# Slots of routed rows: the two kinds of transposes put side by side, the up products three slots ahead

### What does this kernel compute?

```python
logits = xf @ gate_w                      # xf: 4096 tokens x 512, E = 8 experts, H = 256
top_logits, top_idx = jax.lax.top_k(logits, 2)
...
h = gelu(jnp.einsum('nd,edh->neh', xf, w1) + b1)
out_e = jnp.einsum('neh,ehd->ned', h, w2) + b2
routed = jnp.einsum('ne,ned->nd', gates, out_e)
shared = gelu(xf @ shared_w1 + shared_b1) @ shared_w2 + shared_b2
x = x + gb * (routed + shared)
```

### What does the change do?

Transposes of rows are issued four slots ahead, up products three slots ahead, and the transposes of gelu values directly behind those of rows. ScalarE's and VectorE's orders follow; on VectorE the up result moves to the end of the turn. The two last weight pieces are prepared in turns 0 and 2.

```diff
--- before.py
+++ after.py
@@ -364,7 +364,7 @@
 
         S_TURNS = ((1, 1), (1, 2), (1, 3), (2, 1), (2, 3), (3, 0), (3, 2), (3, 3), (4, 2), (4, 3), (5, 0), (5, 2))
 
-        A_TURNS, R_TURNS = (25, 28, 29, 30), (1, 3)
+        A_TURNS, R_TURNS = (25, 28, 29, 30), (0, 2)
 
         def norm_bank(u):
             return b_x if u < LAST else bank[6]
@@ -1085,22 +1085,24 @@
             for t in range(NT):
                 if t == LAST:
                     pe.wait_ge(n2.tab_ok, 1)
-                    at_e = [expert(j) for j in range(3)]
+                    at_e = [expert(j) for j in range(4)]
                 shared_tile(t)
             slot_up(0, at_e[0])
             slot_rows(2)
             slot_up(1, at_e[1])
+            slot_rows(3)
             slot_turn(0)
+            slot_up(2, at_e[2])
             for j in range(NSLOT):
-                if j + 3 < NSLOT:
-                    slot_rows(j + 3)
-                if j + 2 < NSLOT:
-                    slot_up(j + 2, at_e[j + 2])
+                if j + 4 < NSLOT:
+                    slot_rows(j + 4)
                 if j + 1 < NSLOT:
                     slot_turn(j + 1)
+                if j + 3 < NSLOT:
+                    slot_up(j + 3, at_e[j + 3])
                 slot_down(j, at_e[j])
-                if j + 3 < NSLOT:
-                    at_e.append(expert(j + 3))
+                if j + 4 < NSLOT:
+                    at_e.append(expert(j + 4))
 
         @block.scalar
         def _(act):
@@ -1431,16 +1433,18 @@
             slot_gelu(0)
             slot_x(2)
             slot_gelu(1)
+            slot_x(3)
             slot_g(0)
+            slot_gelu(2)
             for j in range(NSLOT):
                 if j in R_TURNS:
                     piece_hi(R0 + 14 + R_TURNS.index(j))
-                if j + 3 < NSLOT:
-                    slot_x(j + 3)
+                if j + 4 < NSLOT:
+                    slot_x(j + 4)
                 if j + 1 < NSLOT:
                     slot_g(j + 1)
-                if j + 2 < NSLOT:
-                    slot_gelu(j + 2)
+                if j + 3 < NSLOT:
+                    slot_gelu(j + 3)
 
         @block.vector
         def _(dve):
@@ -2133,7 +2137,7 @@
 
 
             dve.wait_ge(b_in, 32)
-            e_0, e_1 = expert(0), expert(1)
+            e_0, e_1, e_2 = expert(0), expert(1), expert(2)
             dve.wait_ge(ffn["s"].dn, NB_S * NT)
             last_shared(0)
             last_shared(1)
@@ -2143,23 +2147,26 @@
             last_shared(3)
             slot_u(1, e_1)
             dve.wait_ge(r_in, 16 * (3 * NT - 1))
+            slot_x(3)
             last_residual(0)
             slot_g(0)
-            for g in range(1, NSUB):
+            last_residual(1)
+            slot_u(2, e_2)
+            for g in range(2, NSUB):
                 last_residual(g)
             for j in range(NSLOT):
-                e_next = expert(j + 2) if j + 2 < NSLOT else None
+                e_next = expert(j + 3) if j + 3 < NSLOT else None
                 if j >= 1:
                     slot_o(j - 1)
-                if j + 3 < NSLOT:
-                    slot_x(j + 3)
-                if j + 2 < NSLOT:
-                    slot_u(j + 2, e_next)
+                if j + 4 < NSLOT:
+                    slot_x(j + 4)
                 if j + 1 < NSLOT:
                     slot_g(j + 1)
                 if j in R_TURNS:
                     piece_lo(R0 + 14 + R_TURNS.index(j))
                 slot_gain(j)
+                if j + 3 < NSLOT:
+                    slot_u(j + 3, e_next)
             slot_o(NSLOT - 1)
```

### What did one profiled run look like?

The page is one execution under the profiler, slowest core; times in us unless marked ns, Lnnn a source line. Parts: engine busy times, 40 slices in busy tenths (PEclk is TensorE's granted clock), DMA queues, the critical chain, the costliest instruction groups (busy, mean ns, idle before and its releaser), DMA issues.

```text
span 1894.1 us, 26095 instructions
## 1 busy us (share of the span) xinstructions
PE 1863.3 (98%) x8839; PEld 1530.8 (81%) x8839; DVE 1284.0 (68%) x2663; ACT 656.1 (35%) x1322; POOL 285.9 (15%) x254
## 2 busy tenths in 40 slices
PE   9999999999999999999999999999999979999998
PEld 5888888888888888888888888878887868788886
DVE  6999899865555654556366466466477655699997
ACT  4777776521221111123112222212223322334443
POOL 0000000000000000000001011011020230388884
PEclk9999999999999999999999999999999989999999
DMA  5213212520220111025012432422346985688886
GB/s 196 79 56 110 56 34 85 167 99 13 89 89 18 61 67 49 19 87 180 34 67 78 125 69 79 146 69 78 124 106 225 279 222 207 190 160 154 155 152 95
DMA packets 89228, 206.92 MB, mean 109 GB/s; under 512 B 9803, under 2 KB 26476, under 8 KB 82138
## 3 DMA queue, kind: packets, MB, share of 16 engines
q1 hardware_dynamic: 65530, 144.73, 23.4%
q0 software_dynamic: 23568, 60.51, 15.2%
HBM read 127.13 MB, written 80.51 MB: 110 GB/s over the span
## 4 chain that ended last, share of the span: by engine, by line
PE 82%; POOL 8%; issue 3%; DVE 3%; DMA 3%; ACT 0%; SPq 0%; POOLq 0%; DVEq 0%; ACTq 0%
PE bank L728 13%; PE bank L730 13%; PE bank L729 13%; PE bank L733 12%; PE bank L735 12%; PE bank L734 12%; POOL out L692 5%; POOL rows_t L682 3%; DMA out<-o_t,ids_t 1%; DMA xs<-columns 1%; PE bank L908 1%; PE bank L804 1%; PE bank L750 1%; PE bank L763 1%; PE bank L793 1%
## 5 line engine op out<-in xcount | busy, mean ns | idle before, releaser
L728 PE MATMUL bank<-x_hi,w_blk 128*128 128x512 f32 x1024 | 402.4, 393 | 2.4 <-DVE s_t L1695 1.4
L730 PE MATMUL bank<-x_hi,w_blk 128*128 128x512 f32 x1024 | 398.8, 389 | 0.0
L729 PE MATMUL bank<-x_lo,w_blk 128*128 128x512 f32 x1024 | 398.4, 389 | 0.0
L1695 DVE TENSOR_TENSOR s_t<-act_t,bank 128x512 f32<-128x512 f32 x128 | 87.9, 687 | 263.9 <-PE bank L730 263.6
L1293 ACT ACTIVATE s_hi<-s_t 128x512 fp32r<-128x512 f32 x128 | 80.9, 632 | 431.8 <-DVE s_t L1695 431.8
L728 PEld LDWEIGHTS bank<-x_hi,w_blk 128*128 128x128 f32 x1024 | 192.3, 188 | 41.5 <-DVE s_t L1695 1.5
L730 PEld LDWEIGHTS bank<-x_hi,w_blk 128*128 128x128 f32 x1024 | 192.2, 188 | 40.5
L729 PEld LDWEIGHTS bank<-x_lo,w_blk 128*128 128x128 f32 x1024 | 192.3, 188 | 38.7
L733 PE MATMUL bank<-w_blk,s_hi 128*128 128x512 f32 x512 | 200.0, 391 | 0.0
L735 PE MATMUL bank<-w_blk,s_lo 128*128 128x512 f32 x512 | 199.5, 390 | 0.0
L734 PE MATMUL bank<-w_blk,s_hi 128*128 128x512 f32 x512 | 199.3, 389 | 0.0
(11 more groups left out here) (288 smaller groups left out, 3442.1 us busy)
## 6 DMA issues: line engine op xcount, KB each, us to landing
x_t<-y_scratch SPq DMA_DIRECT2D x16, 1024.0 KB, 5.1
residual<-r_t SPq DMA_DIRECT2D x16, 1024.0 KB, 4.4
columns<-hT SPq DMA_DIRECT2D x16, 1024.0 KB, 6.9
xs<-columns SPq DMA_DIRECT2D x16, 1024.0 KB, 8.4
r_t<-residual SPq DMA_DIRECT2D x15, 1024.0 KB, 5.8
raw<-w_swi POOLq DMA_DIRECT2D x16, 768.0 KB, 4.5
y_scratch<-y_t SPq DMA_DIRECT2D x32, 256.0 KB, 2.6
r_t<-x_tok SPq DMA_DIRECT2D x8, 1024.0 KB, 5.5
```

The costliest lines, as they stand in the source:

```text
L728: nc.tensor.matmul(dst, w[:, 0, col:col + P], rhs_hi, start=start, stop=False)
L729: nc.tensor.matmul(dst, w[:, 0, col:col + P], rhs_lo, start=False, stop=False)
L730: return nc.tensor.matmul(dst, w[:, 1, col:col + P], rhs_hi, start=False, stop=stop)
L1695: nc.vector.tensor_tensor(s_t[:, s % 2, :], act_t[:, s % 2, :], bank[4 + (2 * s + 1) % 3][:, :], ALU.mult).then_inc(f.s_ok, 1)
```

### How long did it take before?

| | before |
|---|---|
| median of 3 runs | 1893.62 us (1891.68 to 1897.67) |
| profiled execution | 1895.92 us, its span 1894.1 us |
| TensorE busy | 1863.3 us (98%) |
| VectorE busy | 1284.0 us (68%) |
| ScalarE busy | 656.1 us (35%) |
| GpSimd busy | 285.9 us (15%) |

### Faster or slower?

The kernel needs nearly the same time, 0.29% more.

| | before | after |
|---|---|---|
| median of 12 runs each | 1893.62 us | 1898.47 us |
| ratio after / before, 95% interval | | 1.0029 (1.0022 to 1.0037) |
| profiled execution | 1895.92 us, span 1894.1 us | 1898.58 us, span 1896.8 us |
| TensorE busy | 1863.3 us (98%) | 1865.8 us (98%) |
| VectorE busy | 1284.0 us (68%) | 1278.7 us (67%) |

A forecast was written before the change was run, and what follows sets the result against it. It took TensorE, at 3.44 us a slot, as the bound. The loop's 3 us over 67 slots, mostly taken up by 2 us of slack, and a start of give or take 1 us summed to +1 us: 1895 us, between 1890.5 and 1902.

The forecast's parts named there:

- the sum: Over the whole kernel: loop excess 3 us, mostly taken up by 2 us of slack, start give or take 1 us: +1 us.
- TensorE sets the pace with 3.44 us a slot, and together the transposes cost what they cost apart.: Slots from 1660 us on: TensorE busy throughout, keeps 3.44 us a slot; six transposes together again cost 0.66 us.
- The new order closes a loop of about 3.5 us.: VectorE and ScalarE in each slot: 2.42 us plus 0.99 us of work, 3.41 us, with hand-offs about 3.5 us.
- the excess, 0.05 us a slot: The loop over TensorE's pace in each slot: some 0.05 us, 3 us over 67 slots.
- 2 us of slack: Up product stands about 2 us behind the xT_lo it needs, which takes up most of the loop's 3 us.
- The start may give or take 1 us.: Start of the slots, where TensorE idled about 3 us in all before: may give or take 1 us.
- The end keeps its last scatters.: End of the kernel: keeps its last scatters, with no time added in the sum.
- was not the bound, as said: GpSimd in the slots: gather and scatter took 3.20 us while behind; it only stretches its gather now.

### Why was the prediction right, and where its sum was too small?

The prediction said 1895 us, within 0.3% of before, in a range of 1890.5 to 1902. The time was 1898.47 us, a ratio of 1.0029 (1.0022 to 1.0037) to before: inside the range and within 0.3%, but with a real loss of 4.85 us where the sum had 1 us. The interval of the ratio crosses 0.3%, so that the time fell within it owes something to luck.

**Main cause.** The kernel lost 4.85 us because VectorE takes the up result as its last work of a turn. That closes a loop without slack: VectorE's xT_lo, gT_lo, gains and up result, then ScalarE's gelu, then its next xT_hi, then xT_lo again, 3.46 us in the trace; and it lays bare 0.33 us of a register load on VectorE, which makes VectorE's own turn 3.46 us as well. TensorE needed 3.45 us a slot before. Putting the up result back ahead of gT_lo and the gains, and nothing else, brought the ratio to 0.9999 (0.9988 to 1.0009). Moving it to the end of the turn in the kernel before, and nothing else, made that kernel slower by a like amount, 1.0035 (1.0024 to 1.0046).

**"TensorE sets the pace with 3.44 us a slot, and together the transposes cost what they cost apart."** Right for the transposes: six together took 0.66 us, as 0.44 + 0.22 apart. Slightly wrong for the slot: with VectorE's order put back, TensorE ran at 3.43 us a slot against 3.45, which is 1.5 us over slots 5 to 60. The gain is in the up product (1.16 us instead of 1.19 us for the same stretch of it); the trace doesn't show why. The changed kernel got none of it: its middle part was 0.36 us longer than before.

**"The new order closes a loop of about 3.5 us."** The mechanism was right and the size nearly: 3.46 us with, and 3.44 us without, the register load beside it. The step that failed is what a loop at TensorE's own pace costs. The prediction charged only the excess, 0.05 us a slot, and let 2 us of slack between xT_lo and the up product pay for most of it. That slack was not there. In the kernel before, an early up product stood 0.20 us behind its xT_lo, and the 1.86 us of the steady part were built up by VectorE's faster turns; in the changed kernel the up product stood 0.20 us behind at the start and 0.14 us in the steady part. What the runs showed instead of a small excess is the loss of recovery. Before, VectorE needed 3.16 us for a turn that TensorE gave it 3.45 us for, and made up 0.29 us in every turn after a delay. In the changed kernel it made up nothing, so each delay of VectorE stayed: the two weight pieces, 2.06 us each in the loop; two stalls of 0.35 us between outputs, each of which the kernel before followed with turns of 3.16 and 3.39 us; and the last slots. The middle, slots 5 to 60, lost only 0.36 us; start and end lost the rest.

**"The start may give or take 1 us."** This term was too small: 2.40 us were lost there beyond the 1.86 us of work that the longer lead moves to the start. TensorE's idle time there rose from 3.05 to 5.40 us, with five up products in a row waiting, the last four of them for xT_lo, 0.20 us behind it. With the up result put back early the start lost 0.62 us. The pieces of weights were not priced inside the loop, although both engines prepare them there.

**"The end keeps its last scatters."** The scatters kept their place behind TensorE's end, but that end came late: 2.02 us were lost in the last ten slots. With fewer up products between them, the transposes of gelu values and the down products waited for ScalarE and VectorE; waits over 0.1 us were 0.98 us of it, and the rest stands in no single wait. With the up result put back early the end lost 0.19 us.

**What the prediction didn't see.** VectorE reads the expert number into a register at the head of each turn. In the kernel before, gT_lo and the gains were queued ahead of it and ran meanwhile; after, only the 0.42 us of the up result's second part did. The output started 0.73 us after the load began, and 0.33 us were left bare, 21.4 us in 64 slots. With the load moved ahead of the up result alone the ratio was 1.0016 (1.0007 to 1.0024), and VectorE then waited 0.31 us a slot for ScalarE instead; with gelu put back one slot alone it was 1.0024 (1.0015 to 1.0034). With both it was 0.998 (0.9971 to 0.9988), faster than before the change. So two limits of the same size stood side by side, and with both gone the kernel with the longer lead was 2.9 us faster than before. How much of that TensorE's order gave is not shown, since VectorE's turn was shorter too, 3.04 us against 3.16.

**GpSimd** was not the bound, as said: its gather went back from 1.25 to 0.99 us, and it waited for outputs (49.4 us, before 18.4 us).

The place of the two weight pieces (turns 0 and 2 instead of 1 and 3) is not the cause: with 1 and 3 the ratio stayed 1.0028 (1.0017 to 1.0039). In that run TensorE waited 2.09 us for the last piece and made it up at 3.43 us a slot, while VectorE's output of slot 60 came at the same place (225.52 us after the last shared product, 225.81 us in the changed kernel). No run took the pieces out of the loop.

### What carries over to other kernels?

When an engine's order is changed, follow each loop through the in-order queues of two engines once around, and compare it with the pace of the bottleneck: a loop that merely equals it already costs time, because no delay at the start, in the middle or at the end is made up any more. Slack seen in a trace may be what a faster turn has built up, and it goes when the turn gets longer. An engine whose busy share is 90% can have no slack at all; its waits tell, by whether it still waits for the bottleneck engine. And look at what runs under a register load before moving the instruction that covers it.

### What did the runs show of the hardware?

A register load on VectorE's sequencer took 0.31 us (median of 68 in the slots of the changed kernel), and the output behind it started 0.73 us after the load began, since a register operation (0.19 us), a check (0.02 us) and a wait instruction (0.05 us) stood between. With 0.42 us of work queued ahead, some 0.33 us of that showed as idle time of the engine, which the waits put down to "issue".

A gap that repeats in every slot was no sign of too few buffers here. The Trainium skill (Perfetto Trace Analysis, Optimization Strategy) says that such a gap on the engine that should be saturated can mean that there is not enough on-chip memory for the next tile. In these traces the gap of 0.33 us went when one load was moved, with every buffer as it was, though a wait of 0.31 us for ScalarE took its place.

TensorE's granted clock stayed at 1.00 in the changed kernel through five waits of 0.69 to 1.14 us in a row, one a slot, and with the pieces in turns 1 and 3 it fell to the lower level (1.2 GHz; the mean of a stretch of 3 us was 0.59 of full speed) after one of 2.09 us, which stretched the step from one product of 512 columns to the next from 0.23 to 0.43 us for about 3 us.

About once in 32 slots, two outputs of VectorE stand 0.35 us further apart than the rest, in the changed kernel and in most others. No experiment touched it, and its cause stays open.
